# One head per 32-row tile of the scores in a cross-attention kernel, with inverse roots taken for two tiles at once

### What does this kernel compute?

```python
def _L0_xattn_ref(x, context, Wq, Wk, Wv):        # NHEADS = 32, HEAD_DIM = 8
    q = x @ Wq.T                                  # (32, 56, 256)
    k_raw = context @ Wk.T                        # (32, 1500, 256)
    v_raw = context @ Wv.T
    ...
    q = _rmsnorm(q)                               # over the 8 numbers of a head
    k = _rmsnorm(k)
    scores = jnp.einsum('bhnd,bhmd->bhnm', q, k) * scale
    attn = jax.nn.softmax(scores, axis=-1)
    out = jnp.einsum('bhnm,bhmd->bhnd', attn, v)
    ...
x = x + jnp.tanh(g_xattn[0]) * _L0_xattn_ref(_layernorm(x, axis=-1), ctx_2048, ...)
```

### What was edited?

Each head takes a whole 32-row tile: its key is stored as (high, low, high, low), its query as (high, high, low, low), and one matmul over 32 rows and 56 columns makes the scores of one head. There are 32 score matmuls to a tile as before, each with its own start and stop. kp and kt are twice as large. GpSimd's q_bd is gone. Mean, inverse root and its refinement are worked out for two tiles at once (64 numbers to a row). The copy of the raw keys out of Y goes from VectorE to ScalarE. Projection runs 6 tiles ahead in place of 5, the context transpose 8 in place of 7.

```diff
-AHEAD_P, AHEAD_N, AHEAD_T = 5, 3, 7
+AHEAD_P, AHEAD_N, AHEAD_T = 6, 3, 8
...
-        kp = sb("kp", [P, KP_BUFS, H // 2, 2, 2 * DH], F16)
-        kt = sb("kt", [P, KT_BUFS, KG, P], F16)
-        q_bd = sb("q_bd", [P, 2, CHUNKS_K, 2, N], F16)
+        kp = sb("kp", [P, KP_BUFS, H, 4, DH], F16)
+        kt = sb("kt", [P, KT_BUFS, CHUNKS_K, P], F16)
...
-            def build_q(n, c):
-
-                src = q_t[:, c, n // 2:n // 2 + 1, HALF * (n % 2):HALF * (n % 2) + N]
-                nc.gpsimd.tensor_tensor(q_bd[:, n % 2, c], src.broadcast_to((P, 2, N)), mask_q[:], ALU.mult
-                                        ).then_inc(qbd_ready, 1)
...
-            for T in range(-AHEAD_P, NT - AHEAD_P):
-                keys_eps(T + AHEAD_P)
-                if T >= 0 and 2 <= T % TILES < 2 + CHUNKS_K and T // TILES + 1 < B:
-                    build_q(T // TILES + 1, T % TILES - 2)
-                keys_rsqrt(T + AHEAD_P)
+            for u in range(NT // 2):
+                keys_eps(u)
+                keys_rsqrt(u)
...
+                if T >= K_BUFS:
+                    act.wait_ge(khat_done, T - K_BUFS + 1)
+                nc.scalar.copy(kc[:, T % K_BUFS], y_keys).then_inc(y_free, 1)
...
-                if is_rows(T + AHEAD_P):
-                    keys_estimate(T + AHEAD_P)
+                if is_rows(T + AHEAD_P) and (T + AHEAD_P) % 2:
+                    keys_estimate((T + AHEAD_P) // 2)
...
-            def keys_out(T):
-                dve.wait_ge(sq_done, T + 1)
-                nc.vector.tensor_copy(kc[:, T % K_BUFS], Y[:, 0:256].rearrange("p (h d) -> p h d", d=DH)
-                                      ).then_inc(y_free, 1)
...
-            hat = khat[:].rearrange("p (g h) d -> p g (h d)", h=2)
+            hat = khat[:].rearrange("p (h o) d -> p h o d", o=1).broadcast_to((P, H, 2, DH))
...
-                nc.vector.tensor_copy(kp[:, T % KP_BUFS, :, 0], hat).then_inc(hi_done, 1)
+                nc.vector.tensor_copy(kp[:, T % KP_BUFS].rearrange("p h (b a) d -> p h b a d", a=2)[:, :, :, 0], hat
+                                      ).then_inc(hi_done, 1)
...
-                nc.vector.tensor_tensor(parts[:, :, 1], hat, parts[:, :, 0], ALU.subtract).then_inc(lo_done, 1)
+                nc.vector.tensor_tensor(parts[:, :, :, 1], hat, parts[:, :, :, 0], ALU.subtract).then_inc(lo_done, 1)
...
-                for g in range(KG):
-                    for part in range(2):
-                        for i in range(4):
-                            rows = slice(32 * i, 32 * i + 32)
-                            tail = nc.tensor.matmul(S[:, i, g * 2 * N:(g + 1) * 2 * N], kt[rows, T % KT_BUFS, g],
-                                                    q_bd[rows, (T // TILES) % 2, part * KG + g]
-                                                    .rearrange("p h n -> p (h n)"),
-                                                    start=(part == 0), stop=(part == 1))
+                n = T // TILES
+                for c in range(CHUNKS_K):
+                    for i in range(4):
+                        rows = slice(32 * i, 32 * i + 32)
+                        tail = nc.tensor.matmul(S[:, i, c * N:(c + 1) * N], kt[rows, T % KT_BUFS, c],
+                                                q_t[rows, c, n // 2, HALF * (n % 2):HALF * (n % 2) + N],
+                                                start=True, stop=True)
```

More of the change, by code:

```diff
@@ L29 @@
 CHUNKS_K = H // 4
-KG = H // 8
-KT_BUFS, KP_BUFS, K_BUFS, C_BUFS = 5, 3, 3, 3
+KT_BUFS, KP_BUFS, K_BUFS, C_BUFS, R_BUFS = 5, 3, 4, 3, 3
 CX_BUFS = 6
@@ L34 @@
 CHUNKS = PAIRS // CT
-AHEAD_P, AHEAD_N, AHEAD_T = 5, 3, 7
+AHEAD_P, AHEAD_N, AHEAD_T = 6, 3, 8
 SEL_W = 4 * VW
-VB = 8
+VB = 9
 LN_EPS, RMS_EPS = 1e-5, 1e-6
@@ L64, in gated_attention_kernel @@
         ident16 = sb("ident16", [P, P], F16)
-        mask2 = sb("mask2", [P, 2])
-        mask_q = sb("mask_q", [P, 2, N], F16)
         mask8 = sb("mask8", [P, 8])
@@ L97, in gated_attention_kernel @@
         q_r = sb("q_r", [P, CT * H])
-        q4 = sb("q4", [P, 2, 2, CT * H // 2, 2, 2 * DH], F16)
+        q4 = sb("q4", [P, 2, CT * H, 4, DH], F16)
         cx = sb("cx", [P, CX_BUFS, D])
@@ L105, in gated_attention_kernel @@
         ksq = sb("ksq", [P, 2, H, DH])
[L106 to L117, removed]
+        kms = sb("kms", [P, R_BUFS, 2, H])
+        kme = sb("kme", [P, R_BUFS, 2, H])
+        kln = sb("kln", [P, R_BUFS, 2, H])
+        kr0 = sb("kr0", [P, R_BUFS, 2, H])
+        kmh = sb("kmh", [P, 2, H])
+        kn1 = sb("kn1", [P, 2, H])
+        c_eps = sb("c_eps", [P, 2, H])
+        c_half = sb("c_half", [P, 2, H])
+        c_three = sb("c_three", [P, 2, H])
+        kn2 = sb("kn2", [P, 2, H])
+        kn3 = sb("kn3", [P, 2, H])
+        kr = sb("kr", [P, R_BUFS, 2, H])
         kc = sb("kc", [P, K_BUFS, H, DH])
         khat = sb("khat", [P, H, DH])
-        kp = sb("kp", [P, KP_BUFS, H // 2, 2, 2 * DH], F16)
-        kt = sb("kt", [P, KT_BUFS, KG, P], F16)
-        q_bd = sb("q_bd", [P, 2, CHUNKS_K, 2, N], F16)
+        kp = sb("kp", [P, KP_BUFS, H, 4, DH], F16)
+        kt = sb("kt", [P, KT_BUFS, CHUNKS_K, P], F16)
         prob = sb("prob", [P, 2, H * N])
@@ L175, in gated_attention_kernel @@
         y_free = sem("y_free")
-        sc_done, expa_done, expb_done, qbd_ready = map(sem, ("sc_done", "expa_done", "expb_done", "qbd_ready"))
+        sc_done, expa_done, expb_done = map(sem, ("sc_done", "expa_done", "expb_done"))
         pv_done, pvs_ready, sel_done, den_done, x1_done = map(sem, (
@@ L556, in _ @@
                     sp.wait_ge(sc_done, T - KT_BUFS + 1)
-                sp.dma_start_transpose(kt[:, T % KT_BUFS], kp[:, T % KP_BUFS].rearrange("p g a r -> p (g a r)")
+                sp.dma_start_transpose(kt[:, T % KT_BUFS], kp[:, T % KP_BUFS].rearrange("p h a d -> p (h a d)")
                                        ).then_inc(kt_ready[T % KT_BUFS], 16)
@@ L587, in _, with keys_eps, keys_rsqrt @@
             tail.then_inc(s_fill, 1)
-            def build_q(n, c):
-                src = q_t[:, c, n // 2:n // 2 + 1, HALF * (n % 2):HALF * (n % 2) + N]
-                nc.gpsimd.tensor_tensor(q_bd[:, n % 2, c], src.broadcast_to((P, 2, N)), mask_q[:], ALU.mult
-                                        ).then_inc(qbd_ready, 1)
[L595 to L604, removed]
+            def keys_eps(u):
+                pool.wait_ge(ms_done, 2 * u + 2)
+                nc.gpsimd.tensor_tensor(kme[:, u % R_BUFS], kms[:, u % R_BUFS], c_eps[:], ALU.add).then_inc(me_done, 1)
+            def keys_rsqrt(u):
+                k = u % R_BUFS
+                pool.wait_ge(me_done, u + 1)
+                pool.wait_ge(r0_done, u + 1)
                 nc.gpsimd.tensor_tensor(kmh[:], kme[:, k], c_half[:], ALU.mult)
                 nc.gpsimd.tensor_tensor(kn1[:], kr0[:, k], kr0[:, k], ALU.mult).then_inc(newton, 1)
-                pool.wait_ge(newton, T * 4 + 1)
+                pool.wait_ge(newton, u * 4 + 1)
                 nc.gpsimd.tensor_tensor(kn2[:], kn1[:], kmh[:], ALU.mult).then_inc(newton, 1)
-                pool.wait_ge(newton, T * 4 + 2)
+                pool.wait_ge(newton, u * 4 + 2)
                 nc.gpsimd.tensor_tensor(kn3[:], kn2[:], c_three[:], ALU.add).then_inc(newton, 1)
-                pool.wait_ge(newton, T * 4 + 3)
+                pool.wait_ge(newton, u * 4 + 3)
                 nc.gpsimd.tensor_tensor(kr[:, k], kn3[:], kr0[:, k], ALU.mult).then_inc(newton, 1)
@@ L615, in _ @@
             pool.wait_ge(s_const, 1)
-            pool.wait_ge(q_done, 1)
-            for c in range(CHUNKS_K):
-                build_q(0, c)
-            for T in range(-AHEAD_P, NT - AHEAD_P):
-                keys_eps(T + AHEAD_P)
-                if T >= 0 and 2 <= T % TILES < 2 + CHUNKS_K and T // TILES + 1 < B:
-                    build_q(T // TILES + 1, T % TILES - 2)
-                keys_rsqrt(T + AHEAD_P)
+            for u in range(NT // 2):
+                keys_eps(u)
+                keys_rsqrt(u)
             ffn_gpsimd(pool)
@@ L639, in _ @@
             for i in range(4):
-                to = wq_t[:].rearrange("p c (g i f) -> p c g i f", g=KG, i=4)[:, :, :, i]
-                of = S[:, 3].rearrange("p (c i g f) -> p c i g f", c=IC, i=4, g=KG)[:, :, i]
+                to = wq_t[:].rearrange("p c (g i f) -> p c g i f", g=CHUNKS_K, i=4)[:, :, :, i]
+                of = S[:, 3].rearrange("p (c i g f) -> p c i g f", c=IC, i=4, g=CHUNKS_K)[:, :, i]
                 tail = nc.scalar.copy(to, of)
@@ L695, in drain_projection, with keys_estimate @@
                 nc.scalar.activation(ksq[:, T % 2], y_keys, ACT.Square, scale=DH ** -0.5).then_inc(sq_done, 1)
-            def keys_estimate(T):
-                k = T % K_BUFS
-                act.wait_ge(me_done, T + 1)
+                if T >= K_BUFS:
+                    act.wait_ge(khat_done, T - K_BUFS + 1)
+                nc.scalar.copy(kc[:, T % K_BUFS], y_keys).then_inc(y_free, 1)
+            def keys_estimate(u):
+                k = u % R_BUFS
```

(51 more changed lines are left out.)

### What did one profiled run look like?

One profiled execution on the slowest core, in us unless ns is written; L12 is line 12 of the kernel. 1 busy time (PEld: TensorE's weight loads), 2 busy tenths in 40 slices (PEclk: granted clock), 3 DMA queues, 4 the chain that ended last, 5 costly groups with the idle time before them and its releaser, 6 DMA issues.

```text
span 1484.2 us, 65540 instructions
## 1 busy us (share of the span) xinstructions
PE 1424.1 (96%) x26474; PEld 1016.1 (68%) x26474; DVE 1075.4 (72%) x2878; ACT 1226.1 (83%) x2971; POOL 761.8 (51%) x2594
## 2 busy tenths in 40 slices
PE   4689999999999999999999999999999999988997
PEld 3457777777777777777777777777777777764664
DVE  6857777777777777777777777777777777756996
ACT  2759898998899998989989898998998898983553
POOL 1045555555555655555555555555565555531221
PEclk9979999999999999999999999999999999998999
DMA  5023444434434444444343433434434344330000
GB/s 121 5 57 82 83 85 84 82 83 83 82 84 81 84 82 83 83 83 84 81 84 82 84 84 83 84 84 84 82 85 82 83 84 83 84 49 1 17 17 19
DMA packets 265415, 109.26 MB, mean 74 GB/s; under 512 B 211723, under 2 KB 265115, under 8 KB 265118
## 3 DMA queue, kind: packets, MB, share of 16 engines
q1 hardware_dynamic: 265118, 105.08, 36.0%
HBM read 52.86 MB, written 1.84 MB: 37 GB/s over the span
## 4 chain that ended last, share of the span: by engine, by line
PE 94%; DVE 2%; ACT 2%; DMA 1%; SPq 1%; issue 0%; DVEq 0%; ACTq 0%
PE Y L1002 37%; PE PV L1026 23%; PE S L1012 13%; PE XC L944 9%; PE Y L449 2%; PE XK L1041 2%; PE S L473 2%; PE PV L491 1%; PE XK L445 1%; PE S L480 1%; PE S L970 1%; DMA wn_kv<-in_L_xattn_Wv_dram 1%; ACT prob L708 1%; PE S L470 1%; PE XK L441 0%
## 5 line engine op out<-in xcount | busy, mean ns | idle before, releaser
L708 ACT ACTIVATE prob<-S 125x896 f32<-125x896 f32 x768 | 666.9, 934 | 3.7 <-PE S L1012 3.7
L830 DVE COPY kc<-Y 128x256 f32<-128x256 f32 x384 | 162.9, 424 | 305.4 <-ACT ksq L695 305.4
L1026 PE MATMUL PV<-prob,v 125*27 125x168 f32 (+1 forms) x9216 | 371.7, 294 | 0.3 <-ACT prob L708 0.3
L1026 PEld LDWEIGHTS PV<-prob,v 125*27 125x27 f32 (+1 forms) x9216 | 246.4, 103 | 61.7 <-issue 0.8
L1002 PE MATMUL Y<-w_hi,cth 128*128 128x512 f32 x768 | 273.2, 437 | 4.5 <-DVE kc L830 4.5
L605 POOL TENSOR_TENSOR kmh<-kme,c_half 128x32 f32<-128x32 f32 x384 | 98.6, 257 | 343.9 <-ACT kr L702 343.9
L1012 PEld LDWEIGHTS S<-q_bd,kt 32*128 32x128 f16 x12288 | 159.5, 93 | 145.9 <-issue 145.9
L1002 PE MATMUL Y<-w_hi,ctl 128*128 128x512 f32 x768 | 243.2, 397 | 0.0
L1002 PE MATMUL Y<-w_lo,cth 128*128 128x512 f32 x768 | 242.2, 396 | 0.0
L692 ACT COPY v<-Y 128x256 f32<-128x256 f32 x384 | 143.1, 373 | 103.7 <-PE Y L1002 103.7
L1012 PE MATMUL S<-q_bd,kt 32*128 32x112 f16 x12288 | 220.1, 209 | 5.1 <-ACT prob L708 5.1
(11 more groups left out here) (147 smaller groups left out, 1652.9 us busy)
## 6 DMA issues: line engine op xcount, KB each, us to landing
cx<-in_ctx_dram SPq DMA_DIRECT2D x384, 125.0 KB
kt<-kp SPq DMA_TRANSPOSE x384, 3.1
xs<-in_x_dram SPq DMA_DIRECT2D x4, 448.0 KB
out_dram<-xs SPq DMA_DIRECT2D x32, 56.0 KB
wn_qkv<-in_L_ffn_W_qkv_dram SPq DMA_DIRECT2D x1, 768.0 KB, 11.7
xs<-in_x_dram SPq DMA_DIRECT2D x4, 64.0 KB
wn_q<-in_L_xattn_Wq_dram SPq DMA_DIRECT2D x1, 256.0 KB, 7.2
wn_kv<-in_L_xattn_Wk_dram SPq DMA_DIRECT2D x1, 256.0 KB, 8.6
```

The source lines that it names most:

```text
L708: nc.scalar.activation(dst, S[0:MT, 2 * half:2 * half + 2, 0:448], ACT.Exp, scale=DH ** -0.5).then_inc(done, 1)
L830: nc.vector.tensor_copy(kc[:, T % K_BUFS], Y[:, 0:256].rearrange("p (h d) -> p h d", d=DH)).then_inc(y_free, 1)
L1026: tail = nc.tensor.matmul(PV[32 * quad:32 * quad + heads * VW, at * N:(at + heads) * N], v9[0:MT, T % VB, h * VW:(h + heads) * VW], prob[0 ...
```

### How long did it take before?

| what | value |
|---|---|
| time, median of 3 (range) | 1485.82 us (1481.05 to 1490.33) |
| profiled execution: time, span | 1486.03 us, 1484.2 us |
| busy over the span | PE 96%, ACT 83%, DVE 72%, POOL 51% |
| busy in the 200 us from 600 to 800 | PE 200.00, ACT 180.66, DVE 144.88, POOL 116.39 us; granted clock 1.00 |
| tiles in these 200 us | 62 |
| DMA queue q1 in these 200 us | 40.8% of 16 engines |
| issue of one context load by the SP queue | 0.47 us |
| ScalarE Ln and Exp of 32 numbers (L700, L702), mean | 271 and 229 ns |

### What was expected?

The prediction took TensorE to bound the 384 tiles; a score stretch shorter by 0.08 us a tile gives 31 us, and 1486 - 31 gives 1455 us. It forecast 1457 us, range 1425 to 1500.

### Did it help?

The edit saved 3.3% of the run time.

The changed kernel took 1435.22 us (median of 4 runs, 1430.02 to 1441.76) against 1484.45 us before (1481.05 to 1490.33): a ratio of 0.9667 with a 95% interval of 0.9616 to 0.9718, 49 us less. The profiled execution is the longest of the four, 1441.76 us with a span of 1440.0 us.

A forecast was written before the change was run, and what follows sets the result against it.

The forecast's parts named there:

- TensorE was never idle before: Chain of waits, kernel before: one tile follows the next after 3.16 us and TensorE, bounding the 384 tiles, never stops.
- The weight loads alone fill 0.41 us, and they stay: Score stretch on TensorE: 32 weight loads remain, so it falls from 0.50 to about 0.42 us, 31 us in all.
- Full halving: Score stretch on TensorE: the raw halving would give 0.25 us a tile, 96 us; the prediction did not believe it.
- The sum: Whole kernel: 0.08 us less in each tile, 384 times, 31 us; 1486 - 31 gives 1455 us.
- ScalarE as the next limit: ScalarE beside the path: stays at about 2.93 us of a 3.08 us period, capping greater gain near 0.2 us a tile.
- The key copy: ScalarE: gains a copy of 256 numbers, 0.27 us from the start of one such operation to the next.
- The transposing DMA: SP queue: doubled transpose, issue doubling from 1.19 us, with the 0.47 us context load holds 2.85 us of 3.08.
- The prediction's rival: Transpose and load hold SP queue or DMA engines 3.3 us a tile: about 1540 us; slower by over 1%: 0.20.
- VectorE and GpSimd: Beside the path: VectorE goes from 2.34 to at most 2.7 us; GpSimd, with half the calls, is free.
- The term for the scores: Score matmuls on TensorE: 0.08 us less in each tile, 384 times, 31 us.

### Why was the prediction right, and where it was not?

The prediction was 1457 us with a range of 1425 to 1500 and 0.62 for faster by over 1%; the kernel took 1435.22 us. Direction and range held, and the gain was 49 us where 31 were forecast.

- **The main cause.** TensorE was the bound of the 384 tiles, and the score matmuls stream 56 columns in place of 112. With the columns put back to 112 and all else of the change kept, the kernel took 1485.08 us (ratio 1.0004, 0.9982 to 1.0026). With the columns alone halved in the old kernel, which leaves out one part of each head's queries, it took 1418.53 us (0.9563). That TensorE was never idle before, as the chain of waits had it, held.
- **The step that failed: "The weight loads alone fill 0.41 us, and they stay".** The prediction took the weight loads as the floor of the score stretch and let it fall from 0.50 to 0.42 us, 31 us in all. The runs showed 0.32 us, and the same 32 loads filled 0.27 us, in the old kernel with halved columns too. So their 0.41 us was no floor but the pace of the matmuls between them: a single load lasted 93 ns before and 91 ns after, while the groups of four, one load to each row tile, followed each other after 49 ns at 112 columns and 26 ns at 56. The term should have been 0.18 us a tile, 69 us. The Trainium skill, "TensorE: Matmul & The Clock Gate", section "Weight-path perf modes — Fast Weight Load (FWL) and DoubleRow", says that a load of 128 weights of a type other than fp32 is split into four parallel chunks and so goes faster than one element at a time. The trace fits this: at a granted clock of 1.00 (2.4 GHz) 128 columns, one in each period, would take 53 ns (an estimate), and a row tile got a new load every 26 ns. No run here switches that mode off.
- **Full halving.** The prediction did not believe that the stretch would fall by half, 0.25 us a tile, and that held: it fell by 0.18 us. The pace of the groups nearly halved, from 49 to 26 ns, while some 0.1 us from the start of the last group to the next stretch stayed.
- **One tile in twelve.** The sum counted 384 equal tiles. In the tile at which a sequence is finished ScalarE also copies 448 numbers of PV, which TensorE waits for, and there halved columns gained nothing (4.11 us before, 4.13 us in the old kernel with halved columns, 4.21 us in the changed one). So the columns alone brought 65.5 us and not 69.
- **ScalarE as the next limit.** The prediction saw it at 2.93 us a tile and as the cap of a greater gain. It was the right engine, and slightly too light: 3.01 us a tile (1078.09 us over 358.5 tiles). The key copy cost about what was said (0.25 us to the next start, 0.27 forecast), but Ln and Exp for 64 numbers rose to 301 and 257 ns from 270 and 229 ns. The mean hides what counts, as Ln and Exp come in every second tile only: with the transposes at their old size ScalarE went, over the tiles read, from one to the next without a gap in 3.25 and 2.71 us by turns, 5.96 us for two tiles where TensorE needs 2 times 2.98 us, and so could make up for nothing that came late. With the copy back on VectorE alone the kernel took 1424.32 us.
- **The transposing DMA.** The prediction let its issue double and put 2.85 us of each tile on the queue that issues it. That was wrong: the issue took 1.23 against 1.19 us. What doubled was the load on the DMA engines, a busy share of 0.81 against 0.42, and landings came later, so that TensorE waited some 19 us for keys. The prediction's rival, in which queue or engines become the period and the kernel takes 1540 us, had this mechanism; it was real and far smaller. With the transpose alone back at its old size, which leaves out the keys of half the heads, the kernel took 1423.84 us.
- **VectorE and GpSimd.** Both stayed off the path, as forecast. VectorE came to 870.59/358.5 = 2.43 us a tile, under the bound of 2.7 us.

So the columns brought 65.5 us, and about 16 to 20 us of it were given back through ScalarE and the DMA; with the key copy on VectorE and the small transpose together the kernel took 1419.43 us. In the 1120 us from 130 to 1250 us, at a granted clock of 1.00, the changed kernel worked through 358.5 tiles, with the copy moved back 362.5, with the small transpose 361.5 and with both 364, as against 364.5 of the old kernel with halved columns. Both edits return something, then; how the loss divides between them is not settled, since their parts add up to more than the whole and the intervals of the times overlap.

That 1435.22 us lies in the range is in part luck. The term for the scores was some 35 us too small (31 us against 65.5 measured), and what the rest of the change would cost was put at nothing; the two errors have opposite signs. Without the second the kernel would have come out near 1419 us, below the range.

### What carries over to other kernels?

The time that weight loads fill in a stretch where they alternate with matmuls is not their floor: it may be the matmuls' pace. Look at what one load lasts and at how far apart they start, and halve the columns in the old kernel first, an edit of a few lines, to read the stretch again. And when the engine that bounds a loop is made faster, add up each other engine per tile, for the worst tile and not only the mean: here ScalarE and the transposes, which held up almost nothing before, took back a quarter of the gain, and each part of the change that adds to them should be made alone and only if it pays.

### What was not expected of the hardware?

- 32 pairs of a 32x128 fp16 weight load and a matmul, in four row tiles, take 0.50 us at 112 columns and 0.32 us at 56, or 15.6 and 10 ns a pair, at a granted clock of 1.00. The time that the loads fill fell with them, from 0.41 to 0.27 us, while one load lasted 93 and 91 ns.
- The issue of a transposing DMA hardly depended on its size here (1.19 us for 128x512 fp16, 1.23 us for 128x1024), while its landing did: 3.1 us in the median in the kernel before and 4.1 us in the changed one with 112 columns, both at TensorE's pace of 3.17 us a tile. In the changed kernel, at a busy share of 0.81, a single one took 6.44 us.
